# Fixed blocks per expert in a routed feed-forward, with joint rows for the last blocks

## The diff under test

Every expert now has two blocks of its own, at fixed places 4 to 19 of the order, whether full or not, and the rows that go beyond them form dynamic blocks: four (places 0 to 3) in the 20 that always run, and up to ten more, run only if more than 20 are needed. For a fixed block the expert is known when the program is built, so the w1 and w3 parts are the stationary operand (24 matmuls of 128 columns in place of six of 512), the product comes out already turned, the four f32 transposes and the second half of the output sum fall away, and the down product is 12 matmuls of 128 columns. The last five of the 20 blocks gather their rows from a new DRAM array that holds the normed row and the base row side by side (1 KB a row), add the base on VectorE and are stored plainly, without the add in the DMA. 15 blocks are gathered ahead of the first store, not 12. The index is built with fewer integer steps and its one-hot in two halves. The matmuls that cleared the banks of the shared down product are gone, and the program branches on the number of blocks after the 20 blocks rather than within them. The diff, cut to its core:

```diff
-BLOCKS = TILES + EXPERTS - 1
+EACH = 2
+OWN = EACH * EXPERTS
+BLOCKS = OWN + TILES - EACH
 RING = 4
 OUTS = 8
 LAST_NORMS = 2
-SLOTS = 20
-AHEAD = 12
+BESIDE_BASE = ((1, 11), (1, 13), (0, 0), (0, 2), (1, 0))
+AHEAD = 15
 IN_FLIGHT = 3
 BESIDE = 4
-FEW = BLOCKS // RING * RING
+FEW = 20
+SPREAD = BLOCKS - OWN
+OWN_FROM = FEW - OWN
...
+        def with_base(k):
+
+            return AHEAD <= k < FEW
+
+        def slot(k):
+
+            if with_base(k):
+                under, v = BESIDE_BASE[k - AHEAD]
+                return (xblk_under if under else xblk_beside)[:, v:v + 2, :]
+            v = k if k < AHEAD else k - FEW + 6
+            return xblk_beside[:, v, :] if v < BESIDE else xblk_under[:, v - BESIDE, :]
+
+        def turns_to_free(k):
+
+            if with_base(k):
+                under, v = BESIDE_BASE[k - AHEAD]
+                return 0 if under and v + BESIDE >= AHEAD else v + 2 + under * BESIDE
+            return 0 if k < AHEAD else k - FEW + 7
...
-        def pipelined(eng, body, lag, few):
-
-            for k in range(FEW - 2):
-                body(k, k % RING, k, BLOCKS)
-            for is_few, end in ((0, BLOCKS), (1, FEW)):
-                with eng.If(few == is_few):
-                    for k in range(FEW - 2, end + lag):
-                        body(k, k % RING, k, end)
+        def pipelined(eng, body, lag):
+
+            for k in range(FEW + lag):
+                body(k, 0, FEW)
+            few = load_few(eng)
+            with eng.If(few == 0):
+                for k in range(FEW - 2, BLOCKS + lag):
+                    body(k, FEW, BLOCKS)
...
+        def own_expert(k):
+
+            return (k - OWN_FROM) // EACH if OWN_FROM <= k < OWN_FROM + OWN else None
+
+        def column(k):
+
+            return OWN + k if k < OWN_FROM else k - OWN_FROM if k < OWN_FROM + OWN else k
+
+        def turns_up_to(k):
+
+            return k + 1 - min(max(k + 1 - OWN_FROM, 0), OWN)
...
+                sp.dma_start(per_tile(x_base[:, 0:P], g), norm2[:, 4 * g:4 * g + 4, :]).then_inc(joined, 16)
+            for g in range(GROUPS):
                 sp.wait_ge(base_ready, g + 1)
                 sp.dma_start(per_tile(out[0:ROWS, :], g), attn_out[:, 4 * g:4 * g + 4, :]).then_inc(base_stored, 16)
+                sp.dma_start(per_tile(x_base[:, P:2 * P], g), attn_out[:, 4 * g:4 * g + 4, :]).then_inc(joined, 16)
...
-                if k >= SLOTS:
-                    pool.wait_ge(blk_turned, k - SLOTS + 1)
-                pool.indirect_dma_start(out=xblk(k), out_offset=None, in_=x_rows,
-                                        in_offset=bass.IndirectOffsetOnAxis(ap=row_in[:, k:k + 1], axis=0),
+                if turns_to_free(k):
+                    pool.wait_ge(blk_turned, turns_to_free(k))
+                rows = x_rows
+                if with_base(k):
+                    pool.wait_ge(joined, 16 * 2 * GROUPS)
+                    rows = x_base
+                pool.indirect_dma_start(out=slot(k).rearrange("q h d -> q (h d)") if with_base(k) else slot(k),
+                                        out_offset=None, in_=rows,
+                                        in_offset=bass.IndirectOffsetOnAxis(ap=row_in[:, column(k):column(k) + 1], axis=0),
                                         ).then_inc(xblk_in[k], 16)
 
             def add_block(k):
 
                 pool.wait_ge(outb_ready, k + 1)
-                pool.indirect_dma_start(out=out, out_offset=bass.IndirectOffsetOnAxis(ap=row_of[:, k:k + 1], axis=0),
-                                        in_=out_blk[k % OUTS], in_offset=None, compute_op=ALU.add
+                pool.indirect_dma_start(out=out, out_offset=bass.IndirectOffsetOnAxis(ap=row_of[:, column(k):column(k) + 1], axis=0),
+                                        in_=out_blk[k % OUTS], in_offset=None,
+                                        compute_op=ALU.bypass if with_base(k) else ALU.add
...
-                if i == 0:
-                    pe.matmul(down_bank[g][:], zeros[:], zeros[:, 0:1].to_broadcast([P, GC]), start=True, stop=False)
...
-            pe.wait_ge(hots_ready, 1)
             for t in range(TILES):
+                if t % (TILES // 2) == 0:
+                    pe.wait_ge(hots_ready, 1 + t // (TILES // 2))
...
+                    pe.wait_ge(gelu_done, GROUPS * IC - 1)
...
+                own = own_expert(k)
+                if own is None:
+                    e = pe.snap(expert_of[k % RING], min_val=0, max_val=EXPERTS - 1)
                 pe.wait_ge(xt_ready, k + 1)
                 if k < 2:
                     pe.wait_ge(base_ready, k + 1)
                 else:
                     pe.wait_ge(prod_ready, k - 1)
                 for w_hl, hb in ((w1_hl, bank[u]), (w3_hl, bank[2 + u])):
+                    if own is not None:
+                        for i in range(IC):
+                            at_i = own * INNER + i * P
+                            for j, (a, b) in enumerate(halves):
+                                mm = pe.matmul(hb[:, i * P:(i + 1) * P], w_hl[:, a, at_i:at_i + P],
+                                               xblk_t[:, k % 3, b * P:(b + 1) * P], start=(j == 0), stop=(j == 2))
+                        mm.then_inc(h_done, 1)
+                        continue
...
-                    few = load_few(pe)
                     load_expert(0, 0)
                     load_expert(1, 1)
                 if n == TURN_SECOND:
                     turn_block(1)
                     pe.wait_ge(w_split, 3)
                     block_ups(0)
+            turn_block(2)
             block_ups(1)
...
+                if live(1) and own_expert(k - 1) is None:
                     pe.wait_ge(prod_ready, k)
-                    if k >= 3:
+                    if k >= 3 and own_expert(k - 3) is not None:
+                        pe.wait_ge(outb_ready, k - 2)
+                    elif k >= 3:
                         pe.wait_ge(prod_low, k - 2)
                     else:
                         pe.wait_ge(base_ready, k + 2)
                     for i in range(IC):
                         mm = pe.transpose(turned[1 - u][:, i * P:(i + 1) * P], prod[:, 1 - u, i * P:(i + 1) * P], ident)
                     mm.then_inc(prod_turned, 1)
-                if live(2):
-                    e2 = pe.snap(expert_of[(v - 2) % RING], min_val=0, max_val=EXPERTS - 1)
+                if live(2) and own_expert(k - 2) is not None:
+                    own = own_expert(k - 2)
                     pe.wait_ge(prod_low, k - 1)
-                    if static is None or static >= 3:
+                    if k >= 4 and own_expert(k - 4) is not None:
+                        pe.wait_ge(outb_ready, k - 3)
+                    elif k < 4:
+                        pe.wait_ge(base_ready, k + 1)
+                    for i in range(IC):
+                        for j, (a, b) in enumerate(((0, 0), (1, 0), (0, 1)) if i == 0 else ((1, 0), (0, 1), (0, 0))):
+                            mm = pe.matmul(turned[u][:, 0:P], (prod_hi, prod_lo)[a][:, u, i * P:(i + 1) * P],
+                                           w2_hl[:, own * IC + i, b, :],
+                                           start=(i == 0 and j == 0), stop=(i == IC - 1 and j == 2))
+                    mm.then_inc(y_done, 1)
...
+                    own = own_expert(k - 1)
+                    if own is None:
+                        act.wait_ge(prod_turned, turns_up_to(k - 1))
+                    else:
+                        act.wait_ge(prod_ready, k)
+                    if k >= 3:
                         act.wait_ge(y_done, k - 2)
-                    act.activation(prod_hi[:, 1 - u, :], turned[1 - u][:], ACT.Copy).then_inc(prod_high, 1)
+                    act.activation(prod_hi[:, 1 - u, :], turned[1 - u][:] if own is None else prod[:, 1 - u, :], ACT.Copy
...
+            dve.tensor_scalar(blocks_i0[:], counts, float((EACH - 1) * P + 1), float(P - 1), ALU.max, ALU.add)
...
-            then_wait(dve.tensor_copy(slot_i[:], slot_f[:]))
-            dve.tensor_scalar(lane_nth_i[:, 0, :], slot_i[:], P - 1, None, ALU.bitwise_and)
-            then_wait(dve.tensor_scalar(lane_nth_i[:, 1, :], slot_i[:], 7, None, ALU.logical_shift_right))
-            then_wait(dve.tensor_copy(lane_nth[:], lane_nth_i[:]))
+            dve.tensor_tensor(nth_of[:, 0:OWN].rearrange("q (e i) -> q e i", i=EACH),
+                              blocks_start[:].unsqueeze(2).to_broadcast([P, EXPERTS, EACH]),
+                              cst[:, C_DYN:C_DYN + EACH].unsqueeze(1).to_broadcast([P, EXPERTS, EACH]), ALU.add)
+            then_wait(dve.tensor_scalar(slot_down[:], slot_f[:], -(P - 1) / 2, WHOLE_BLOCKS, ALU.add, ALU.add))
+            dve.scalar_tensor_tensor(out=lane_nth[:, 0, :], in0=slot_down[:], scalar=WHOLE_BLOCKS, in1=slot_f[:],
+                                     op0=ALU.subtract, op1=ALU.subtract)
+            then_wait(dve.tensor_scalar(lane_nth[:, 1, :], slot_down[:], WHOLE_BLOCKS, 1.0 / P, ALU.subtract, ALU.mult))
...
```

(143 more changed lines are left out.)

29 lines of the change are left out of this document (10 added, 19 removed).

## The computation

```python
h = take(W.T, x)                               # 2048 rows of 128
h = h + attn(layernorm(h))                     # tanh recurrence, gate, output projection
xf = layernorm(h)
logits = xf @ gate_w.T                         # 8 experts, top 1, weight softmax of one = 1
y = silu(xf @ w1[e].T) * (xf @ w3[e].T) @ w2[e].T    # e: the expert of the row, inner 512
y = y + gelu(xf @ sw1.T) @ sw2.T               # shared, exact gelu
out = h + y
```

## Baseline

| what | value |
|---|---|
| time, median of 3 runs | 178.74 us (178.38 to 179.56) |
| the profiled execution's own time | 178.78 us |
| its span | 177.0 us |
| TensorE matmul busy | 137.2 us (78%) |
| VectorE busy | 125.1 us (71%) |
| ScalarE busy | 102.5 us (58%) |
| GpSimd busy | 83.8 us (47%) |
| TensorE busy from 117 to 135 us | 16.93 of 18 us |
| TensorE busy from 135 to 155 us | 20.00 of 20 us |
| GpSimd busy from 135 to 155 us | 16.28 of 20 us |

### Its profile

One profiled execution on the slowest core, in us unless ns is written; L12 is line 12 of the kernel. 1 busy time (PEld: TensorE's weight loads), 2 busy tenths in 40 slices (PEclk: granted clock), 3 DMA queues, 4 the chain that ended last, 5 costly groups with the idle time before them and its releaser, 6 DMA issues. The chain is left out here.

```text
span 177.0 us, 3209 instructions
## 1 busy us (share of the span) xinstructions
PE 137.2 (78%) x989; PEld 100.6 (57%) x989; DVE 125.1 (71%) x362; ACT 102.5 (58%) x237; POOL 83.8 (47%) x77
## 2 busy tenths in 40 slices
PE   0104997778898888888599999879999999999510
PEld 0103875556666656677354698647667766666300
DVE  1245585947499985799968839668888888887610
ACT  2000454499989993476878993437565766564200
POOL 3767873910000000143300278740877778788760
PEclk9999999999999999999999999999999999999955
DMA  5565345999000000011110024150232244353340
GB/s 131 175 185 143 104 107 163 313 394 397 22 0 0 4 0 4 0 63 59 59 63 0 0 61 146 49 163 4 32 47 48 30 50 41 33 47 36 31 46 0
DMA packets 9955, 14.37 MB, mean 81 GB/s; under 512 B 1936, under 2 KB 4624, under 8 KB 9936
## 3 DMA queue, kind: packets, MB, share of 16 engines
q1 hardware_dynamic: 5904, 10.45, 17.2%
q0 software_dynamic: 4032, 3.67, 14.0%
HBM read 10.71 MB, written 3.41 MB: 80 GB/s over the span
## 5 line engine op out<-in xcount | busy, mean ns | idle before, releaser
L431 POOL DMA_INDIRECT out<-w_sb,row_of x20 | 31.4, 1572 | 11.9 <-DVE w_sb L1234 7.3
L484 PE MATMUL bank<-states,sq_sb 128*128 128x128 f32 x112 | 27.3, 327 | 6.5 <-ACT states L726 1.2
L658 PE MATMUL bank<-w_hl,xblk_t 128*128 x120 | 29.2, 379 | 0.3 <-issue 0.3
L412 POOL TENSOR_TENSOR rstd<-vareps,cst 128x2 f32<-128x2 f32 x8 | 5.7, 709 | 45.8 <-DVE vareps L877 45.8
L484 PEld LDWEIGHTS bank<-states,sq_sb 128*128 128x128 f32 x112 | 17.6, 198 | 15.0 <-ACT states L726 14.7
L482 PE MATMUL bank<-x_in,sq_sb 128*128 128x128 f32 x112 | 23.5, 292 | 1.6 <-ACT x_in L719 1.5
L726 ACT ACTIVATE states<-bank 128x128 f32<-128x128 f32 x56 | 15.5, 276 | 12.3 <-PE bank L484 12.1
L836 ACT ACTIVATE w_sb<-bank,factor 128x512 f32<-128x512 f32 x20 | 13.7, 687 | 13.0 <-PE bank L658 12.9
L424 POOL DMA_INDIRECT w_sb<-x_rows,row_in x16 | 18.0, 1122 | 4.9 <-issue 4.9
L482 PEld LDWEIGHTS bank<-x_in,sq_sb 128*128 128x128 f32 x112 | 18.1, 202 | 2.7 <-ACT x_in L719 1.6
L380 POOL DMA_INDIRECT emb_rows<-emb,tok_sb x16 | 15.6, 972 | 6.5 <-issue 4.3
(11 more groups left out here) (162 smaller groups left out, 278.5 us busy)
## 6 DMA issues: line engine op xcount, KB each, us to landing
w_sb<-w SPq DMA_DIRECT2D x24, 256.0 KB, 5.8
x_rows<-norm SPq DMA_DIRECT2D x4, 256.0 KB, 2.4
out<-attn_out SPq DMA_DIRECT2D x4, 256.0 KB, 2.7
late<-places SPq DMA_DIRECT2D x1, 619.5 KB, 7.0
sw_sb<-sw SPq DMA_DIRECT2D x2, 256.0 KB, 2.9
cst<-consts SPq DMA_DIRECT2D x1, 420.0 KB, 3.8
sq_sb<-sq SPq DMA_DIRECT2D x1, 384.0 KB, 3.9
out<-w_sb,row_of POOLq DMA_INDIRECT x20, 3.4
```

The lines of the kernel that those rows point to most:

```text
L431: pool.indirect_dma_start(out=out, out_offset=bass.IndirectOffsetOnAxis(ap=row_of[:, k:k + 1], axis=0), in_=out_blk[k % OUTS], in_offset=N ...
L484: pe.matmul(pre, at, states[:, i * COLS:(i + 1) * COLS], start=False, stop=True).then_inc(pre_ready, 1)
L658: mm = pe.matmul(hb[:], xblk_t[:, k % 3, b * P:(b + 1) * P], w[:, bass.ds(e * INNER + a * EXPERTS * INNER, INNER)], start=(j == 0), stop=( ...
```

## Forecast, written ahead of the run

TensorE was taken to bound the stretch where the change acts, with GpSimd close behind. 178.7 - 5.6 (fixed blocks) - 1.0 (front and branch) + 0.3 (given up by GpSimd) = 172.4 us, range 169.5 to 175.5 us.

## On the chip

Faster: a run takes 4.1% less time than it did.

The changed kernel takes 171.56 us, the median of four runs (171.20 to 171.94); the kernel before takes 178.92 us on the same chip, also in four runs. The ratio is 0.9588, with a 95% interval of 0.9549 to 0.9627, so the time falls by 4.1%. The profiled execution's span is 169.4 us, 7.6 us shorter than before. In the experiments some executions of a kernel were 1.5% or more slower than its others, at a lower granted clock: the medians given there contain them, the ratios leave them out.

The account below looks back on a forecast made before the run.

Parts of the forecast that it names:

- A block on TensorE gets 0.35 us shorter, 16 of them 5.6 us: Steady block loop: 36 matmuls of 128 columns plus the turn take 2.15 us instead of 2.50 us; 5.6 us for 16.
- TensorE bounds the end and GpSimd follows it: Block loop to the end: TensorE never idle, GpSimd close behind to about 164 us, giving up some tenths of 5.6 us.
- GpSimd has less to do, and a plain store is not dearer: GpSimd's 20 stores: five gathers between them instead of eight; GpSimd follows TensorE if plain stores cost no more than adding ones.
- Fifteen gathers run where GpSimd was idle, so they are free: Ahead of the first store: fifteen gathers run in GpSimd's idle time, leaving five between stores instead of eight.
- The front and the branch give 1 us: Ahead of the blocks four clearing matmuls and some index steps go, and no branch breaks the loop: about 1 us.
- The writes to the joint array do not delay the gathers: The added 2 MB of plain writes run beside the shared feed-forward and should not delay the gathers; no time charged.
- some tenths: At the very end: a fixed block's shorter way from product to output saves some tenths of a us, outside the sum.
- the part of it that GpSimd took back: GpSimd, running close behind TensorE, gives up some tenths of the blocks' saving; 0.3 us in the sum.
- The other side: More than 20 blocks needed, so ten more run at 2.50 us each: about 197 us; slower by over 1% had chance 0.05.

## Afterwards

### Why the prediction was right in size and wrong in what sets the end

The forecast was 172.4 us, the measurement 171.56 us, and 178.92 us for the kernel before. The main cause of the gain is that GpSimd's line of DMAs got shorter, with its outputs ready in time for it: from the start of the first store to that of the last it took 46.3 us before and 40.4 us after, and that is 5.9 us of the span's 7.6 us. Step by step:

**A block on TensorE gets 0.35 us shorter, 16 of them 5.6 us.** The step held, and its size was a little short: 2.50 us became 2.12 us, so 0.38 us and 6.1 us in all. A stream of pairs of weight load and matmul with 128 columns went at 56 ns a pair. The Trainium skill, page "TensorE: Matmul & The Clock Gate", section "Back-to-back issue gap", has about 81 ns as the sustained spacing for 128 columns; here 36 of them took 2.01 us at a granted clock of 1.00, and the measurement decides. As an estimate from the page's figure, 36 pairs of 81 ns and 0.11 us for the turn come to 3.0 us, so the block would have been slower than before.

**TensorE bounds the end and GpSimd follows it.** This step failed. GpSimd sets the end: in the changed kernel the last output is ready 4.6 us before its store begins, and behind its first store GpSimd never waits for VectorE beyond its gap of 0.30 us between DMAs. With the adding stores and the eight gathers between stores put back, and the faster arithmetic kept, the kernel took 178.12 us (ratio to the kernel before 0.992, 0.986 to 0.998), with 46.6 us from first to last store against 46.3 us before. The prediction had GpSimd close behind, and in the kernel before both limits did lie almost on each other: 20 stores of 1.86 us and 8 gathers of 1.29 us are 47.5 us of GpSimd, and 20 blocks of 2.50 us are 50 us of TensorE. TensorE's being busy 20 of 20 us in the middle hid this; GpSimd was preparing DMAs for 16.3 us of the same 20, and its gaps of 0.30 us, which do not count as busy, filled the rest.

**GpSimd has less to do, and a plain store is not dearer.** The prediction made this a condition, and what it took for slack sets the time. With both the adding stores and the eight gathers between stores put back, the end came 5.2 us later from the first gather on; with the old arithmetic put back it came 4.4 us later. A plain store takes 0.95 to 0.99 us to issue, an adding one 1.55 us or more. With only the adding form put back in the last five blocks the kernel took 175.98 us (ratio 0.984 against 0.959), in the profile 3.5 us more from the first gather on: 2.3 us in four intervals, 0.6 us in the last store and 0.6 us behind it.

**Fifteen gathers run where GpSimd was idle, so they are free.** Half true. GpSimd had stood idle for 5.86 us ahead of its first store, but the first output now comes 2.8 us earlier, at 120.0 us, and the extra gathers hold the first store back to 122.81 us. With twelve ahead and eight between, the kernel took 174.04 us and its profile was 1.9 us longer, not 3.9 us: 3.9 us more behind the first store, 2.0 us less ahead of it. About half of the 2.0 us is waiting for earlier gathers to land.

**The front and the branch give 1 us.** In detail this missed. The index is not earlier: its first use moved from 100.43 to 100.66 us. What moved is the first up product of the blocks (112.94 to 111.45 us) and with it the first output, 2.8 us earlier, of which the first store could use 0.76 us. This does not come from the stationary weights: with the old arithmetic put back the first output was as early, 19.3 us after the first gather, against 22.3 us in the kernel before. Which of the changes ahead of the blocks gives it was not tried apart. With these changes and the faster arithmetic, but GpSimd's old line, the kernel gained 0.8%. The branch had cost TensorE 0.45 us in the kernel before.

**The writes to the joint array do not delay the gathers.** As far as the traces show this held for the first twelve gathers: from the start of the first to the end of the twelfth it was 17.3 us before and 17.0 us after. Three of the fifteen gathers waited for earlier ones to land, 3.4 us in all, and none before; no run left the writes out, so whether they have a part in that stays open.

**Sum.** TensorE's side gained more than was forecast: the last output is ready at 158.60 us, 11.0 us earlier than before, of which the blocks' step explains 6.1 us and the earlier first output 2.8 us. Of the other 2.1 us, 1.2 us lie in the last blocks, which no longer have transposes or a second half of the output sum (the prediction spoke of some tenths and left them out of its sum), 0.45 us in the branch, and 0.4 us in the last product of the kernel before, which took 1.23 us and not 0.83 us at a granted clock of 0.50. GpSimd could follow only 6.6 us of the 11.0 us, and its shorter end, 1.0 us that the prediction did not have, gives the rest of the 7.6 us. So it was by chance that 172.4 us came out near: a gain on TensorE forecast at 6.6 us was 11.0 us, and the part of it that GpSimd took back, forecast at 0.3 us, was 4.4 us.

**The other side** was more than 20 blocks, with about 197 us. It did not occur: 20 stores ran.

Both lines had been nearly equal, so both had to get shorter. With GpSimd's line shortened and the old arithmetic, the kernel took 175.77 us (ratio 0.982, 0.974 to 0.991), and the last outputs held GpSimd's last five stores back; with the fast arithmetic and GpSimd's old line it took 178.12 us (0.992, 0.986 to 0.998); with both 171.56 us (0.959, 0.955 to 0.963). All three have the changes ahead of the blocks. Neither of the first two reaches half of the gain by its middle value, though the interval of the first one does.

The Trainium skill, page "Perfetto Trace Analysis", section "Identifying the Most-Contended Engine", takes the engine with the highest occupancy as the one to improve first. Here the end was set by GpSimd, which was busy 47% of the span, less than any other engine. Even from 140 to 150 us in the changed kernel TensorE was busy for 10.00 of 10 us (its weight loads for 9.94 us) and GpSimd for 8.17 us, with nothing but its gaps between DMAs in the rest.

### What to carry to other kernels

Where one engine feeds another in a loop, write down the period of each with the gaps between instructions included, and the length of each one's whole line to the end; a saving is worth only the distance to the next one. Look at how long a finished result waits for the instruction that carries it off: next to nothing (0.28 us here before) names the engine that computes, or both at once; a wait that grows (4.6 us here after) names the one that carries. Work moved ahead of a loop into idle time is free only as long as the loop itself does not begin earlier.

### What the runs showed of the hardware

- The issue of an indirect DMA on GpSimd with 128 rows took mostly 0.94 to 1.02 us as a gather (a few of the first twelve up to 2.11 us) and 0.95 to 0.99 us as a plain store, but 1.55 to 1.82 us as an adding store, each with a gap of 0.30 us behind it. A gather of 1 KB rows costs 0.99 us, as one of 512-byte rows between stores did (0.99 us), so joining two arrays' rows was free on GpSimd; the data of the joint gathers landed in 3.2 to 3.6 us (medians of two groups), that of the others in 2.7 us.
- The busy time of such a DMA is its preparation and not its transfer: a store of 1.56 us landed 3.2 to 4.4 us after its issue. By the Trainium skill, page "Perfetto Trace Analysis", section "DMA Instruction — SWDGE (GPSIMD)", the profiler's end is where the last descriptor is written and not where the data has moved, and the trace agrees.
- 24 stationary loads for 24 matmuls of 128 columns were hardly dearer than 6 for 6 of 512: the up products of a block take 1.33 us (130.18 to 131.51 us) against 1.30 us (132.50 to 133.80 us in the kernel with the arithmetic put back).
- In the kernel before, TensorE's granted clock was 1.00 up to 168 us and 0.50 (1.2 GHz) from 168 to 170 us, and from 164 to 168 us TensorE had been busy for 1.96 us; eight matmuls took 1.23 us there and 0.83 us just before. The changed kernel's last product, ending about 158 us, was still at 1.00.
